# Two pairs of attribute adds per group in the first scatter stage of a graph network kernel

### Which function is being tuned?

```python
edge_index = jnp.stack([src, dst])                        # 25000 edges, 100000 nodes
x = _layernorm(x + _L0_gnn_ref(x, src, dst, edge_type_32, edge_weight1, ...))   # edge messages, sum by dst
x = _layernorm(x + _L1_gnn_ref(x, edge_index, edge_weight, W, b))               # edge messages, sum by dst
x = _layernorm(x + _L2_gnn_ref(x, edge_index, edge_attr_96, ...))               # uses the mean below
x = _layernorm(x + _L3_gnn_ref(x, src, dst, W1, b1, W2, b2))                    # attention over edges

# in _L2_gnn_ref: the mean of the edge attributes by source node
def scatter_mean(vals, idx, num_segments):
    s = jax.ops.segment_sum(vals, idx, num_segments=num_segments)
    cnt = jax.ops.segment_sum(jnp.ones((vals.shape[0],), vals.dtype), idx, num_segments=num_segments)
    return s / jnp.maximum(cnt, 1.0)[:, None]
agg = scatter_mean(edge_attr, row, x.shape[0])            # row = edge_index[0]
```

### Which lines change?

In the first scatter stage, from group 14 on, each group issues two pairs of attribute adds (n = 2(t-14) and 2(t-14)+1, both of one tile of totals), so 72 pairs run in that stage. The other 28 are spread over the 50 groups of the second edge stage. The loads, source comparisons, totals matmuls and copies of a tile follow its first pair, through `attr_starts`.

```diff
 def attr_pairs(second, t):
 
-    in_first = G - ATTR_FROM
+    in_first = 2 * (G - ATTR_FROM)
     in_second = 2 * G - in_first
     if second:
         pairs = range(in_first + t * in_second // G, in_first + (t + 1) * in_second // G)
     else:
-        pairs = range(t - ATTR_FROM, t - ATTR_FROM + 1)
+        pairs = range(2 * (t - ATTR_FROM), 2 * (t - ATTR_FROM + 1))
     return [(Turn(n // 4, n // 2 % 2), n % 2) for n in pairs if n >= 0]
...
             q1["y_read_scalar"].all(pe, J)
-            attr_starts(False, G - 2)[0].now(pe, q1["attr_kept"])
+            attr_starts(False, G - 1)[0].now(pe, q1["attr_kept"])
```

### Where does the old version spend its time?

How to read it: one execution, slowest core, us unless ns; L and a number is a source line. 1 busy time by engine, 2 the same in 40 slices (tenths; PEclk the granted TensorE clock), 3 DMA queues, 4 the chain that set the end, 5 groups by cost and what they waited for, 6 DMA issues and landing times.

```text
span 5561.8 us, 94628 instructions
## 1 busy us (share of the span) xinstructions
PE 4208.1 (76%) x22525; PEld 3327.5 (60%) x22525; DVE 4291.8 (77%) x12012; ACT 3172.2 (57%) x6822; POOL 3955.1 (71%) x7373
## 2 busy tenths in 40 slices
PE   4599996555555399999999999999978888777200
PEld 3478885444444377777777777777744446666100
DVE  8877776888887589999999999999954445555577
ACT  0088884333333278888888888888841114444466
POOL 6646777788777777777777777777777774555544
PEclk6599997666666699999999999999989999999655
DMA  8898975888887622222222222222212223444588
GB/s 289 305 348 242 260 150 130 234 239 236 234 244 218 160 79 92 92 92 90 87 92 92 88 89 92 92 90 87 92 59 78 77 78 92 93 96 91 168 306 289
DMA packets 416682, 843.09 MB, mean 152 GB/s; under 512 B 106079, under 2 KB 212458, under 8 KB 372586
## 3 DMA queue, kind: packets, MB, share of 16 engines
q1 hardware_dynamic: 256842, 634.49, 33.1%
q0 software_dynamic: 140800, 101.79, 12.7%
q10 hardware_dynamic: 18848, 104.72, 4.8%
HBM read 468.58 MB, written 372.20 MB: 151 GB/s over the span
## 4 chain that ended last, share of the span: by engine, by line
PE 37%; POOL 11%; DMA 8%; issue 4%; DVE 2%; ACT 1%; SPq 0%; POOLq 0%; DVEq 0%; ACTq 0%
PE yB L1614 14%; PE yA L1614 11%; PE bk L1614 9%; POOL x L724 4%; DMA x<-fd,uniq 4%; PE bk L1625 3%; POOL fb L720 3%; DMA fb<-x,dst_x 2%; DMA row<-x 2%; POOL fa L720 2%; ACT big L1608 1%; DVE f_st L1330 1%; DVE fc L1264 0%; PE yA L1850 0%; POOL f_y L896 0%
## 5 line engine op out<-in xcount | busy, mean ns | idle before, releaser
L724 POOL DMA_INDIRECT agg<-fd,uniq x400 | 684.5, 1711 | 256.9 <-issue 194.6
L724 POOL DMA_INDIRECT x<-fd,uniq x200 | 314.0, 1570 | 278.4 <-DMA x<-fd,uniq 171.2
L1533 ACT ACTIVATE x2s<-vb,nbias,nry 128x128 f32<-128x128 f32 x784 | 323.5, 483 | 294.4 <-POOL fd L838 259.6
L1614 PE MATMUL bk<-fc,big 128*128 128x128 f32 x3200 | 391.3, 282 | 52.0 <-ACT fd L1591 46.9
L1625 PE MATMUL bk<-ident,fc 128*128 128x128 f32 x400 | 88.6, 361 | 445.8 <-DVE fc L1127 408.8
L1614 PEld LDWEIGHTS bk<-fc,big 128*128 128x128 f32 x3200 | 375.7, 196 | 72.0 <-issue 35.3
L724 POOL DMA_INDIRECT attr<-ag,uniq x200 | 330.5, 1652 | 116.1 <-issue 78.3
L1614 PEld LDWEIGHTS bk<-w4s,prod 128*128 128x128 f32 x3136 | 365.5, 192 | 63.2 <-issue 34.7
L1614 PE MATMUL bk<-w4s,prod 128*128 128x128 f32 x3136 | 397.8, 280 | 4.5 <-DVE t L1190 2.8
L838 POOL TENSOR_TENSOR fd<-x2s,b4b 128x512 f32<-128x512 f32 x196 | 343.2, 1751 | 24.9 <-issue 24.7
L1625 PEld LDWEIGHTS bk<-ident,fc 128*128 128x128 f32 x400 | 58.3, 183 | 458.0 <-DVE fc L1127 417.5
(11 more groups left out here) (290 smaller groups left out, 14350.0 us busy)
## 6 DMA issues: line engine op xcount, KB each, us to landing
agg<-row ACTq DMA_DIRECT2D x49, 1024.0 KB
agg<-row SPq DMA_DIRECT2D x49, 1024.0 KB, 6.5
fa<-x SPq DMA_DIRECT2D x196, 256.0 KB, 2.6
fc<-agg SPq DMA_DIRECT2D x196, 256.0 KB, 2.9
x<-fe SPq DMA_DIRECT2D x196, 256.0 KB, 2.3
out_dram<-big SPq DMA_DIRECT2D x49, 1024.0 KB, 4.8
rr_low<-ends SPq DMA_DIRECT2D x150, 256.0 KB, 3.9
attr<-zeros SPq DMA_DIRECT2D x49, 776.0 KB, 8.4
```

Of the source, the lines that this page charges most:

```text
L724: nc.gpsimd.indirect_dma_start(tab, bass.IndirectOffsetOnAxis(unique(tr.t, j, v), 0), tiles[j], None, compute_op=ALU.add).then_inc(done, 16)
L1533: last = nc.scalar.activation(x2s[:, tr.s, j, :], vb[:, tr.s, j, :], ACT.Identity, bias=nbias[:, before.s, 0, j:j + 1], scale=nry[:, befor ...
L1614: return nc.tensor.matmul(o, l, r, start=(k == 0), stop=(k == n - 1))
```

### What were the times without the change?

| what | before |
|---|---|
| median of 3 runs | 5549.5 us (5545.3 to 5565.37) |
| the profiled execution, its own time | 5563.59 us |
| its span | 5561.8 us |
| granted TensorE clock, mean | 0.861 |
| PE busy | 4208.1 us (76%) |
| DVE busy | 4291.8 us (77%) |
| ACT busy | 3172.2 us (57%) |
| POOL busy | 3955.1 us (71%) |
| attribute adds (200), first and last start | 476.2 and 1928.3 us |
| first gather of the second edge stage (POOL) | 916.55 us |
| first table add of the second edge stage (POOL) | 944.32 us |

### What did the forecast say?

GpSimd was taken to bound the first scatter stage and VectorE to limit the second edge stage's gain: 5549.5 + 230 (first stage) - 114 (second edge stage) = 5665 us, range 5600 to 5735 us.

### Did it help?

Slower: a run takes 8.5% more time than it did.

The changed kernel took 6023.87 us (median of four runs, 6014.66 to 6027.95), the kernel before 5547.4 us on the same terms: a ratio of 1.0847, with a 95% interval of 1.082 to 1.0874. That is some 476 us more, four times what was forecast and far outside the range.

What follows compares the result with a forecast made beforehand.

Steps and rivals of the forecast that it cites:

- The direction: Whole kernel: forecast slower, with chances of 89% slower, 6% the same and 5% faster.
- So GpSimd takes over the first stage at about 18.6 us a group: First scatter stage, 36 groups: GpSimd's eight issues and a landing wait set 18.6 us a group instead of 12.2.
- the forecast's own two parts: First scatter stage: landing wait and extra issues on GpSimd, together 230 us more over 36 groups.
- The landing: First scatter stage: GpSimd stands still between a group's two pairs until the first has landed, taken as 3.7 us.
- The issues: First scatter stage: eight adds a group on GpSimd, 14.9 us of issue, over the 12.2 us a group of before.
- That the second pair has to wait: First scatter stage: both pairs of a group share one tile of totals, so the second waits until the first has landed.
- The third mis-sized term: Second edge stage: losing 36 pairs and the double groups' waits, it falls to some 870 us, 114 us less.
- That GpSimd held that stage before: Second edge stage before the change: GpSimd issues nearly back to back and holds the group at 19.7 us.
- another engine would stop the gain early: Second edge stage: it does not get all of GpSimd's 134 us and about 50 us, since VectorE limits it.
- VectorE's own work ... allows about 17.4 us: Second edge stage: VectorE's work, with small gaps and waits for loaded rows, allows about 17.4 us a group.
- The lower TensorE clock: First scatter stage: TensorE idles more and its clock may fall to 0.66 as in the second, GpSimd staying later.
- The rival outcome: First pair mostly landed in time: 15.0 us a first-stage group, 100 us more; second sheds 134 us; 5515 us; no separate chance.

### Why was the prediction wrong?

The direction was right: with two pairs of attribute adds per group the first scatter stage became much slower than the second edge stage became faster. The size was wrong, 5665 us forecast and 6023.87 us measured, since one step failed outright and three terms were mis-sized.

The step that failed: "So GpSimd takes over the first stage at about 18.6 us a group". That counted eight issues and a landing in GpSimd's row and let everything else run beside it; no term stood for a wait of ScalarE that comes back to GpSimd. The measured group took 25.9 us. The main cause of the measured outcome is a ring through the two buffers of attribute totals: ScalarE's copy into such a buffer waits until the adds of the tile two before have landed. After the change the last of these was issued two groups before, instead of three, and what GpSimd and TensorE need next comes behind this copy in ScalarE's order. ScalarE stood there for 402.5 us between 500 and 1300 us, and GpSimd for 208.2 us behind it. With four buffers instead of two and nothing else changed, the kernel took 5804.04 us, 220 us less. The Trainium skill, "PSUM — Partial Sum Buffer", section "Engine vs sequencer instructions", calls ScalarE's queue strict FIFO; by that, a copy of sums that is ready can't pass one that waits. The trace agrees: the distances and the copy of the sums ran 0.4 and 2.8 us after the copy of the totals began, and nothing ran in the 14.19 us before it.

The 491 us that the 36 groups gained divide by the runs like this:

| cause | shown by | 36 groups, us | us |
|---|---|---|---|
| ring through ScalarE's copy | four buffers instead of two | 931.8 to 721.8 | 210 |
| one open landing between pairs | second pairs into a table of their own as well | 721.8 to 554.9 | 167 |
| eight issues in place of six | what is left over the kernel before | 554.9 to 440.4 | 114 |

The changed kernel's own trace agrees with the first two rows: in the 36 groups GpSimd stood 232.1 us for ScalarE's copy of the sums and 182.4 us between the pairs. The split holds in this order of the edits; the table of its own was not tried with two buffers. The third row is the least certain, as the kernel before took 469.4 us instead of 440.4 for these groups in a run that was altered only in the stage behind.

The second and the third row are the forecast's own two parts. It had 230 us for them together (133 for the landing, 97 for the issues), and they are 281 us. The landing was taken as 3.7 us of hole from three holes of the second edge stage; it was 5.1 us on average (182.4 us in 36 groups), and from 2.5 to 9.0 us. In the first stage the pair that must land stands behind four sum adds; that this makes it longer was not tested. The issues were taken as 14.9 us against 12.2; with the holes left the group took 15.4 us.

That the second pair has to wait was read correctly. The Trainium skill, "DMA: Bandwidth & Descriptors", section "Rules for kernel authors", says that an accumulating DMA reads its destination and writes later, so that another one's write in between is lost, and to wait for the earlier one's semaphore. No run here shows such a loss; the kernel's waits follow the rule, and the price of this one is the 167 us.

The third mis-sized term is what the second edge stage gives back: 114 us forecast, 45 us measured. That GpSimd held that stage before agrees with a run in which two of VectorE's three root refinements were left out there: the kernel before gained nothing (ratio 1.0052, 1.0013 to 1.0091), so VectorE did not hold it. It was right too that another engine would stop the gain early, but "VectorE's own work ... allows about 17.4 us" was too low: the stage went on at about 19 us a group. VectorE still waited for loaded rows (92.7 us in 800 us), and the same cut on the changed kernel gave 31 us, half of what it would give if VectorE alone held the stage. The loads themselves waited 652.5 of 800 us for the store of the block two before. So the likely limit is a ring in the residual (load, VectorE, ScalarE, store), of 37.9 us for two blocks, in which ScalarE began to scale a block 12.6 us after its scale was ready. This was argued from the trace and not tried.

The lower TensorE clock was given no price, and nothing in the runs asks for one: no matmul stands in the turn of 28.1 us that could be followed through the engines. It was 0.75 between 600 and 800 us after 0.99 before, while TensorE was 57% busy after 96%, and it came back to 0.81 with four buffers and 0.93 with the second table as well, with the work. The rival outcome, a kernel at 5515 us because the first pair has mostly landed when the second is due, was far off: the second pair waited in all 36 groups, 2.5 us at the least.

### What carries over to other kernels?

When work is made denser, count not only the engine that issues it, but each buffer on its way: with two buffers and a tile every group in place of every second, the same wait reaches back two groups and not three, and it stalls whatever stands behind it on the engine that fills the buffer. Ask what an in-order engine does next after a wait, and who needs that; here a copy that was needed only after the sums, but stood ahead of them, held up four engines. Moving it behind them was not tried. The trace of the kernel before had the sign: the same copy waited 7.3 us in all in the first stage, but 120.1 us between 1100 and 1930 us, where some groups already had two pairs. Work moved out of a stage pays only down to the next limit of that stage, and that can be a turn through several engines (here, by the trace alone, one that allows two blocks in flight) even where no engine is full.

### What did the runs show of the hardware?

A landing of indirect adds isn't one number. The last pair of a group of the changed kernel, issued after the first had landed and with nothing behind it, had landed at most 1.7 to 4.5 us after its last issue ended (34 groups, by the start of the copy that waited for it). A first pair behind four sum adds left holes of 2.5 to 9.0 us, 5.1 us on average, and the same with four buffers: 2.4 to 8.8 us, 5.1 us on average. The rate at which indirect adds are taken was not the limit at 25.9 us for eight: with the second table eight went out in 15.4 us, with DMA busy 0.89 of its time at 231 GB/s between 600 and 800 us:

```profile
600.00:800.00 200.00, 169.45 (x1065) 146.59 (x1065) 125.07 (x304) 133.14 (x347) 162.67 (x102) 0.93 0.89 231
```
